# A gated graph network on eight cores: a new instruction order on every engine

## What was changed

No instruction is added or taken away. The lists of PE, ACT, DVE and POOL are written in another order from end to end, and in `h_split`, `reset_h`, `new_part` and `last_new_part` the waits are written in another order. At the start, DVE's `t_low(0)` and `first_n_lo(0)` now stand ahead of `stats1(2)`. Near the end, `conv_y(2)` stands behind the last graph's `conv_g_last`, and `conv_x2(2)` stands ahead of `add_in(19)`. The middles of the lists are left out here:

```diff
             def h_split(k):
 
                 if layer(k) == 0:
+                    pe.wait_ge(t_lo, k + 1)
+                    pe.wait_ge(t_hi, k + 1)
                     pe.wait_ge(v_hi_done, 1)
                     pe.wait_ge(v_lo_done, 1)
-                    pe.wait_ge(t_hi, k + 1)
-                    pe.wait_ge(t_lo, k + 1)
                 else:
+                    pe.wait_ge(h_lo_done, k - B + 1)
                     pe.wait_ge(h_hi_done, k - B + 1)
-                    pe.wait_ge(h_lo_done, k - B + 1)
 
...
-            warm_up(10); flip(0); warm_up(5); z_h(0); r_h(0); flip(1); unite(0); gather_hi(0); gather_lo(0)
-            r_h(1); hn(0); z_h(1); gather_hi(1); gather_lo(1); flip(2); z_p(0); r_hi(0); r_lo(0); r_hi(1)
-            new_p(0); z_p(1); gather_hi(2); r_lo(1); z_h(2); gather_lo(2); flip(3); new_p(1); hn(1)
...
-            r_h(16); r_hi(16); hn(16); r_lo(16); z_h(16); flip(18); gather_hi(17); new_p(16); gather_lo(17)
-            z_p(16); gather_hi(18); r_h(17); flip(19); r_hi(17); r_lo(17); hn(17); gather_lo(18); z_h(17)
-            new_p(17); z_p(17); flip_end(0); r_h(18); r_hi(18); r_lo(18); hn(18); gather_hi(19); gather_lo(19)
-            new_p(18); z_h(18); z_p(18); flip_end(1); hn(19); r_h(19); r_hi(19); r_lo(19); z_h(19); z_p(19)
-            new_p(19); flip_end(2); keep_up(2); conv_g(0); keep_up(1); flip_last(0); keep_up(1); flip_last(1)
-            conv_y(0); conv_g(1); conv_g(2); conv_y(1); conv_y(2); conv_g_last(1); conv_g_last(0)
-            conv_y_last(1); conv_y_last(0)
+            warm_up(10); flip(0); warm_up(5); z_h(0); r_h(0); hn(0); flip(1); gather_hi(0)
+            gather_lo(0); unite(0); r_h(1); z_h(1); gather_hi(1); gather_lo(1); r_hi(0); r_lo(0)
+            z_p(0); flip(2); r_hi(1); z_p(1); r_lo(1); new_p(0); hn(1); new_p(1); gather_hi(2)
+            flip(3); z_h(2); gather_lo(2); r_h(2); hn(2); unite(1); r_hi(2); r_lo(2); z_p(2)
+            gather_hi(3); gather_lo(3); new_p(2); r_h(3); flip(4); z_h(3); r_hi(3); z_p(3)
...
+            z_p(16); r_h(17); r_hi(17); r_lo(17); hn(17); flip(19); gather_hi(18); gather_lo(18)
+            new_p(17); z_h(17); z_p(17); flip_end(0); r_h(18); r_hi(18); gather_hi(19); r_lo(18)
+            hn(18); new_p(18); gather_lo(19); z_h(18); z_p(18); flip_end(1); r_h(19); r_hi(19)
+            hn(19); r_lo(19); z_h(19); z_p(19); flip_end(2); new_p(19); keep_up(2); conv_g(0)
+            flip_last(0); keep_up(1); flip_last(1); keep_up(1); conv_g(1); conv_g(2); conv_y(0)
+            conv_y(1); conv_g_last(1); conv_g_last(0); conv_y(2); conv_y_last(1); conv_y_last(0)
...
-            v_high(); first_n_hi(0); t_high(0); sum_adj(0, 0); first_n_hi(1); t_high(1); u_high(0); p_high(0)
-            norm1(2); first_n_hi(2); p_high(1); t_high(2); update_gate(0); reset_gate(0); norm1(3)
-            first_n_hi(3); update_gate(1); t_high(3); reset_gate(1); p_high(2); candidate(0); sum_adj(1, 0)
...
-            reset_gate(19); update_gate(19); relu_h2(0); candidate(19); copy_g(0); relu_h2(1); relu_h2(2)
-            copy_g(1); scale_y(0); copy_g(2); scale_last_h2(); scale_y(1); copy_last_g()
-            store(1)
+            v_high(); first_n_hi(0); t_high(0); first_n_hi(1); t_high(1); p_high(0); u_high(0)
+            norm1(2); p_high(1); reset_gate(0); update_gate(0); t_high(2); first_n_hi(2); norm1(3)
+            reset_gate(1); first_n_hi(3); t_high(3); candidate(0); p_high(2); update_gate(1)
...
+            reset_gate(19); update_gate(19); relu_h2(0); candidate(19); relu_h2(1); copy_g(0)
+            relu_h2(2); copy_g(1); scale_last_h2(); copy_g(2); scale_y(0); copy_last_g()
+            scale_y(1); store(1)
...
             def reset_h(k):
                 c = graph(k)
+                dve.wait_ge(r_done, k + 1)
                 dve.wait_ge(hn_ready, k + 1)
-                dve.wait_ge(r_done, k + 1)
                 nc.vector.scalar_tensor_tensor(rhn[c][:], ps_hn[:, 0:N], b_hh[:, 2:3], r_g[c][:], ALU.add,
                                                ALU.mult).then_inc(rhn_done, 1)
...
             def new_part(k):
                 a = ps_in[k % 2][:, 0:N]
+                dve.wait_ge(n_done, k + 1)
                 dve.wait_ge(z_done, k + 1)
-                dve.wait_ge(n_done, k + 1)
                 nc.vector.scalar_tensor_tensor(a, z_g[graph(k)][:], 1.0, a, ALU.subtract, ALU.mult).then_inc(zn_done, 1)
...
             def last_new_part(t):
                 a = tile(ps_in[1], t)
+                dve.wait_ge(n_done, UNITS)
                 dve.wait_ge(z_done, UNITS)
-                dve.wait_ge(n_done, UNITS)
                 nc.vector.scalar_tensor_tensor(a, tile(z_g[LAST], t), 1.0, a, ALU.subtract, ALU.mult).then_inc(zn_done, 1)
...
-            stats1(0); moments1(0); add_eps(0); norm1(0); stats1(1); moments1(1); stats1(2); add_eps(1)
-            first_n_lo(0); t_low(0); moments1(2); norm1(1); bias_rz(); add_eps(2); edges(0); negate_mean(2)
-            first_n_lo(1); t_low(1); edges(1); stats1(3); p_low(0); moments1(3); u_low(0); add_eps(3); edges(2)
-            negate_mean(3); p_low(1); first_n_lo(2); t_low(2); reset_h(0); edges(3); add_in(0); first_n_lo(3)
...
-            reset_h(17); new_h(16); add_in(17); p_low(18); conv_x2(0); new_part(17); stats2(0); new_h(17)
-            moments2(0); reset_h(18); scale2(0); negate_mean2(0); add_in(18); p_low(19); conv_x2(1)
-            new_part(18); stats2(1); new_h(18); reset_h(19); moments2(1); add_in(19); conv_x2(2); scale2(1)
-            negate_mean2(1); stats2(2); last_new_part(0); moments2(2); last_new_h(0); scale2(2)
-            last_new_part(1); negate_mean2(2); last_new_h(1); last_x2(0); last_x2(1); last_stats2(0)
-            last_stats2(1); moments2(3); scale2(3); center_last(); scale_last_h2(); result(2); copy_last_g()
-            last_result(1); last_result(0)
+            stats1(0); moments1(0); add_eps(0); norm1(0); stats1(1); moments1(1); add_eps(1)
+            t_low(0); first_n_lo(0); norm1(1); edges(0); stats1(2); first_n_lo(1); moments1(2)
+            t_low(1); add_eps(2); edges(1); bias_rz(); negate_mean(2); p_low(0); u_low(0)
+            stats1(3); moments1(3); add_eps(3); negate_mean(3); p_low(1); reset_h(0); edges(2)
...
+            new_h(16); add_in(17); p_low(18); conv_x2(0); stats2(0); new_part(17); moments2(0)
+            reset_h(18); new_h(17); add_in(18); p_low(19); scale2(0); conv_x2(1); new_part(18)
+            stats2(1); new_h(18); negate_mean2(0); moments2(1); reset_h(19); scale2(1); conv_x2(2)
+            add_in(19); stats2(2); negate_mean2(1); moments2(2); last_new_part(0); scale2(2)
+            last_new_h(0); last_new_part(1); negate_mean2(2); last_new_h(1); last_x2(0)
+            last_x2(1); last_stats2(0); last_stats2(1); moments2(3); scale2(3); center_last()
+            scale_last_h2(); copy_last_g(); result(2); last_result(1); last_result(0)
...
-            root1(0); v_low(); root1(1); root1(2); shift1_of(2); root1(3); shift1_of(3); join_h(0); join_h(1)
-            old_part(0); join_h(2); old_part(1); join_h(3); h_low(4); old_part(2); h_low(5); old_part(3)
...
+            root1(0); v_low(); root1(1); join_h(0); root1(2); shift1_of(2); root1(3); shift1_of(3)
+            join_h(1); old_part(0); old_part(1); join_h(2); join_h(3); old_part(2); h_low(4)
...
```

More of the change, by code:

```diff
@@ L385, in _ @@
             pe.wait_ge(warm_ready, 1)
-            warm_up(10); flip(0); warm_up(5); z_h(0); r_h(0); flip(1); unite(0); gather_hi(0); gather_lo(0)
-            r_h(1); hn(0); z_h(1); gather_hi(1); gather_lo(1); flip(2); z_p(0); r_hi(0); r_lo(0); r_hi(1)
-            new_p(0); z_p(1); gather_hi(2); r_lo(1); z_h(2); gather_lo(2); flip(3); new_p(1); hn(1)
-            gather_hi(3); gather_lo(3); r_h(2); unite(1); r_hi(2); r_lo(2); hn(2); z_p(2); new_p(2); r_h(3)
-            r_hi(3); flip(4); r_lo(3); z_h(3); z_p(3); gather_hi(4); hn(3); gather_lo(4); flip(5); new_p(3)
@@ L391, in _ @@
[L391 to L400, removed]
@@ L401, in _ @@
-            z_h(13); gather_hi(14); hn(13); gather_lo(14); z_p(13); flip(15); r_h(14); r_hi(14); hn(14)
-            r_lo(14); new_p(13); gather_hi(15); flip(16); new_p(14); gather_lo(15); z_h(14); z_p(14); hn(15)
-            r_h(15); r_hi(15); r_lo(15); gather_hi(16); z_h(15); gather_lo(16); new_p(15); flip(17); z_p(15)
-            r_h(16); r_hi(16); hn(16); r_lo(16); z_h(16); flip(18); gather_hi(17); new_p(16); gather_lo(17)
-            z_p(16); gather_hi(18); r_h(17); flip(19); r_hi(17); r_lo(17); hn(17); gather_lo(18); z_h(17)
@@ new lines, in _ @@
+            gather_lo(0); unite(0); r_h(1); z_h(1); gather_hi(1); gather_lo(1); r_hi(0); r_lo(0)
+            z_p(0); flip(2); r_hi(1); z_p(1); r_lo(1); new_p(0); hn(1); new_p(1); gather_hi(2)
+            flip(3); z_h(2); gather_lo(2); r_h(2); hn(2); unite(1); r_hi(2); r_lo(2); z_p(2)
+            gather_hi(3); gather_lo(3); new_p(2); r_h(3); flip(4); z_h(3); r_hi(3); z_p(3)
+            r_lo(3); hn(3); gather_hi(4); flip(5); new_p(3); gather_lo(4); z_h(4); r_h(4)
```

(94 more changed lines are left out.)

2 lines of the change are left out of this document (removed).

## The computation

```python
h = relu(layernorm(x))
A = (adj != 0)
for l in range(5):                       # gated recurrent layers
    m   = h @ weight[l]
    agg = A^T @ m
    gi, gh = agg @ w_ih.T + b_ih, h @ w_hh.T + b_hh
    r = sigmoid(i_r + h_r);  z = sigmoid(i_z + h_z)
    n = tanh(i_n + r * h_n)
    h = (1 - z) * n + z * h
x = x + h * mask
h = relu(layernorm(x))
d = (sum(adj, -1) + 1e-5) ** -0.5
x = x + d * (adj @ (d * (h @ w))) + bias # graph convolution
```

## The kernel as it stood

| | before |
|---|---|
| time, median of 3 | 82.52 us (82.41 to 82.69) |
| span of the profiled execution, slowest core | 80.2 us (cores 79.1 to 80.2) |
| granted PE clock, mean per core | 0.995 to 1.000 |
| PE busy | 75.2 us (94%) |
| DVE busy | 64.1 us (80%) |
| ACT busy | 58.7 us (73%) |
| POOL busy | 44.1 us (55%) |
| DMA moved | 4.19 MB |

### One profiled run, no edit

One profiled execution on the slowest core, in us unless ns is written; L12 is line 12 of the kernel. 1 busy time (PEld: TensorE's weight loads), 2 busy tenths in 40 slices (PEclk: granted clock), 3 DMA queues, 4 the chain that ended last, 5 costly groups with the idle time before them and its releaser, 6 DMA issues.

```text
span 80.2 us, 1910 instructions; the slowest of 8 cores (79.1 to 80.2 us)
## 1 busy us (share of the span) xinstructions
PE 75.2 (94%) x572; PEld 71.6 (89%) x572; DVE 64.1 (80%) x202; ACT 58.7 (73%) x163; POOL 44.1 (55%) x71
## 2 busy tenths in 40 slices
PE   4996899999999999999999999999999999999970
PEld 4995799989989999989999989999999999778850
DVE  0455998999689799777889799678897999998560
ACT  6143489998789879857888998879797674857810
POOL 4055518992921583614830933588763477776920
PEclk9999999999999999999999999999999999999999
DMA  0959999500000000000000000000000000000052
GB/s 13 213 124 307 280 296 306 229 8 4 0 4 0 0 0 8 4 0 0 0 0 0 8 0 0 0 0 12 0 0 0 0 0 0 0 0 8 0 189 73
DMA packets 2889, 4.19 MB, mean 52 GB/s; under 512 B 320, under 2 KB 1600, under 8 KB 2880
## 3 DMA queue, kind: packets, MB, share of 16 engines
q1 hardware_dynamic: 2736, 3.94, 16.9%
q10 hardware_dynamic: 144, 0.13, 0.5%
HBM read 3.55 MB, written 0.52 MB: 51 GB/s over the span
## 4 chain that ended last, share of the span: by engine, by line
PE 76%; DVE 10%; DMA 6%; issue 4%; SPq 2%; DVEq 0%
DMA xs<-x 6%; PE ps_p L244 6%; PE ps_p L254 6%; PE ps_t L227 5%; PE ps_t L208 3%; PE ps_in L288 3%; PE ps_in L283 3%; PE ps_z L272 3%; PE ps_in L284 3%; PE ps_r L272 3%; PE ps_hn L272 3%; PE ps_hn L273 3%; PE ps_hn L274 3%; PE ps_r L283 3%; PE ps_r L274 3%
## 5 line engine op out<-in xcount | busy, mean ns | idle before, releaser
L799 POOL TENSOR_TENSOR zh<-z_g,h 128x256 f32<-128x256 f32 x20 | 14.9, 746 | 13.2 <-ACT z_g L465 12.9
L792 POOL TENSOR_TENSOR h_lo<-h,h_hi 128x256 fp32r<-128x256 f32 x16 | 11.8, 737 | 9.3 <-ACT h_hi L453 9.2
L605 DVE SCALAR_TENSOR_TENSOR rhn<-ps_hn,wr,r_g 128x256 f32<-128x256 f32 x20 | 9.6, 481 | 1.9 <-ACT r_g L459 1.0
L459 ACT ACTIVATE r_g<-ps_r,b_rz 128x256 f32<-128x256 f32 x19 | 9.0, 474 | 2.1 <-PE ps_r L288 2.1
L465 ACT ACTIVATE z_g<-ps_z,b_rz 128x256 f32<-128x256 f32 x19 | 9.0, 475 | 2.0 <-PE ps_z L288 1.9
L612 DVE TENSOR_TENSOR ps_in<-ps_in,rhn 128x256 f32<-128x256 f32 x20 | 8.6, 428 | 1.1 <-PE ps_in L288 0.4
L470 ACT ACTIVATE ps_in<-ps_in,wr 128x256 f32<-128x256 f32 x20 | 8.9, 445 | 0.7 <-DVE ps_in L612 0.7
L618 DVE SCALAR_TENSOR_TENSOR ps_in<-z_g,ps_in 128x256 f32<-128x256 f32 x19 | 8.1, 425 | 1.4 <-ACT ps_in L470 1.3
L598 DVE TENSOR_TENSOR p_lo<-ps_p,p_hi 128x256 fp32r<-128x256 f32 x20 | 8.4, 419 | 0.7 <-ACT p_hi L449 0.6
L449 ACT ACTIVATE p_hi<-ps_p 128x256 fp32r<-128x256 f32 x20 | 7.7, 386 | 1.2 <-PE ps_p L254 0.8
L244 PE MATMUL ps_p<-edge,n_hi 128*128 128x256 f32 x40 | 8.6, 296 | 0.0
(11 more groups left out here) (148 smaller groups left out, 261.5 us busy)
## 6 DMA issues: line engine op xcount, KB each, us to landing
adjs<-adj SPq DMA_DIRECT2D x4, 256.0 KB, 6.1
adjts<-adj_t SPq DMA_DIRECT2D x4, 256.0 KB, 7.7
xs<-x SPq DMA_DIRECT2D x4, 128.0 KB, 4.3
out<-y SPq DMA_DIRECT2D x3, 128.0 KB, 1.8
wf<-w_first SPq DMA_DIRECT2D x1, 256.0 KB, 5.8
wm<-w_rest SPq DMA_DIRECT2D x1, 256.0 KB, 6.7
wt<-w_tail SPq DMA_DIRECT2D x1, 196.0 KB, 7.0
wr<-w_recur SPq DMA_DIRECT2D x1, 195.0 KB, 2.7
```

Source lines behind the costliest of these rows:

```text
L459: nc.scalar.activation(r_g[graph(k)][:], r_bank[k][:, 0:N], ACT.Sigmoid, bias=b_rz[:, 0:1]).then_inc(r_done, 1)
L605: nc.vector.scalar_tensor_tensor(rhn[c][:], ps_hn[:, 0:N], b_hh[:, 2:3], r_g[c][:], ALU.add, ALU.mult).then_inc(rhn_done, 1)
L792: nc.gpsimd.tensor_tensor(h_lo[c][:], h[c][:], h_hi[c][:].bitcast(F32), ALU.subtract).then_inc(h_lo_done, 1)
L799: nc.gpsimd.tensor_tensor(zh[c][:], z_g[c][:], h[c][:], ALU.mult).then_inc(zh_done, 1)
```

## Measured

Change in run time: +1.6%.

The changed kernel takes 84.15 us (median of 4 runs, 83.6 to 85.03) beside 82.54 us for the old one on the same chip: a ratio of 1.016, 95% interval 1.011 to 1.022. Run again later beside three variants it took 83.76 us against 82.16 us, a ratio of 1.019 (1.015 to 1.023). The change makes the kernel slower by 1.3 to 1.6 us where 0.4 us faster was forecast.

The account below looks back on a forecast made before the run. The prediction took PE to bound the kernel from 8.3 us on. From 82.52 us it took off 0.5 us for the earlier start after new waits and added 0.1 us at the end: 82.1 us, range 81.4 to 82.8 us.

Parts of the forecast that it names:

- PE is the bound from 8.3 us on: From 8.3 us PE is fully busy with unchanged work, so only an earlier start or a shorter end can help.
- With the low split of graph 0 ahead of graph 2's statistics: At the start, DVE writes the split by about 7.0 us; PE's first gate product comes up to 1.2 us earlier.
- New short waits of some 0.7 us: PE waits on graph 2's and 3's normalisation, which hang on loads and ACT; about 0.5 us of gain is left.
- The middle keeps PE full in another order: Later in the kernel, DVE and ACT, busy 8.46 and 8.57 of 10 us, have slack enough to keep PE full.
- the strongest way to the other side: Over PE's full 60 us, a dozen new 0.1 us waits give 83.0 us; chance of slower by over 0.3%: 0.18.
- The end loses 0.1 us net: Graph 2's later last product frees perhaps 0.3 us; its 0.61 us DVE result precedes the last two: 0.1 us lost.
- The swapped waits count as nothing: Waits written in another order release the same instructions at the same events, so they were counted as nothing.
- The sum: Whole kernel: 82.52 us less 0.5 us plus 0.1 us lost at the end gives 82.1 us.

## Afterwards

### Why the prediction was wrong

The main cause: in the new order PE starts half a microsecond earlier and is then held up on the way, so that at 18 us it is 0.9 to 1.0 us late, and from there PE is full for 45 us and passes the lag on. At the end graph 2's and graph 1's results are made late, so the stores leave almost together, and the last of them lands later than it need. The new first 28 us alone, in the old kernel, took 83.46 against 82.02 us. One exchange of two calls of ACT at the end of the changed kernel took it from 83.76 to 83.16 us.

Step by step, each step of the prediction in short and then what was measured:

- PE is the bound from 8.3 us on, and an order can change only the start and the end. Right from about 18 us on: the lag was 0.99 us behind `new_p(2)` and 0.98 us behind `z_p(17)`, 45 us later. Between 8.3 and 18 us the new order made PE wait. And a bound that gives nothing back carries a loss just as faithfully as a gain.
- With the low split of graph 0 ahead of graph 2's statistics, PE's first gate product moves from 8.34 to about 7.1 us, up to 1.2 us earlier. The direction was right, the size off. The 8.34 was the slowest core's; the median core began at 7.73 in the old kernel and 7.27 in the new, a gain of 0.46 us (0.53 in the repeat).
- New short waits of some 0.7 us, at the normalisations of graphs 2 and 3, leave a gain of 0.5 us. This step failed. PE went from 0.46 us early to 0.99 us late, so the new delays are 1.45 us, twice the estimate and more than the whole gain, and the largest arose elsewhere. Two things made them. First, what the split was moved ahead of was needed too: with both low splits of graph 0 moved ahead of graph 2's statistics in the old kernel, and nothing else, the sum under graph 1's root came late, POOL's root and DVE's normalisation after it, PE waited 1.2 us for the next transpose, and the kernel took 82.53 against 82.02 us. The new order does move that sum forward, but then the second shows: a normalisation of graph 1 on DVE begins 0.07 us after POOL began its join of graph 0 and takes 1.01 instead of 0.60 us. And two edge masks take 1.30 us beside another join, 0.42 us the first and 0.95 us the second, with the low split that PE needs behind them; the second mask was slow in the old kernel too (0.85 us), but stood behind that split. With the join moved away in the changed kernel, the normalisation took 0.60 us on all cores; with one mask behind the split as well, PE's lag fell from 0.89 to 0.38 us. The prediction priced each operation by its mean and never asked what POOL was doing in the same moment.
- The Trainium skill's page "SBUF — State Buffer", section "Who interferes with whom", states that VectorE and GpSimd share a pair of SBUF ports under an exclusive lock. An instruction of VectorE in a two-port mode, or with two SBUF inputs against a GpSimd instruction that reads, contends for it: whoever issues first has the pair for the whole instruction, and the other blocks. The traces agree: 1.01 against 0.60 us for the TENSOR_SCALAR on two 128x128 tiles, and, with the new end put behind the old middle, 0.72 against 0.16 us for a TENSOR_SCALAR and 0.59 against 0.15 us for an operation with two SBUF inputs, both of only two elements per partition and each ending with its POOL neighbour. They agree as well on what is not held up: the low splits of the transpose, which read one SBUF tile and a PSUM tile, took 0.41 us also when they began during a join (54 cases in five traces). One case differs, and there the measurement decides: during POOL's root, which works on two elements for 0.7 to 0.8 us, 40 splits with two SBUF inputs began and took 0.42 us, as they do alone (0.43 at most). So POOL does not hold DVE up during all of that instruction.
- The middle keeps PE full in another order. Right, as the lag stays the same for 45 us. So the strongest way to the other side that I named, a dozen new waits of 0.1 us over the 60 us, was the wrong one. Its time was nearer than my forecast, but by luck; it was given as 83.0 us, and a dozen such waits on the forecast of 82.1 us would be 83.3.
- The end loses 0.1 us net: 0.3 us freed by the later product of graph 2, and a little more lost by its result, then ahead of the last ones. This step failed as well. The last result ended 1.25 us late where the last tile of h was 0.92 us late, so 0.3 us was lost in the products and results. Little was freed, because the gathering product of the last graph, which was to start earlier, waits for DVE's scaling of its input (PE idle 0.3 us); measured from the last tile of h it starts 0.1 us earlier. The other store engine was not followed at all. ACT's scaling of graph 1 now stands behind its copy of the last gathered tile, POOL's sum behind that, and ACT's store behind that: issued at 79.12 us, beside SP's last store at 79.10, where the old kernel's ACT issued it at 76.84. The last store to land took 2.44 us from issue to landing instead of 1.72. With ACT's scaling of graph 1 put ahead of that copy, and nothing else, the kernel was 0.60 us faster, and the last store took 2.07 us.
- The swapped waits count as nothing. Right: in the old order alone they gave a ratio of 0.9988 (0.9968 to 1.0007).
- The sum counted the start as a gain under all its terms. With ACT's exchange, POOL's join of graph 0 put back behind its shifts and DVE's mask of graph 3 behind graph 2's splits, all in the changed kernel, it took 82.92 against 82.08 us: 0.8 us of the 1.6 us is left. In its trace PE is still 0.66 us late at 18 us, the last result 0.9 us late, and graph 2's last product and result are still in front of the last ones. What each of these is worth in time was not tried apart. Nor did the time settle how much of what the two front moves win reaches the end: about 0.2 us by the ratios with ACT's exchange (1.0087 against 1.0114), 0.5 us without it (1.0137 against 1.0194), all with overlapping intervals.

### What to carry to other kernels

When an engine is full for most of a kernel, follow its list to the first mark at which old and new order have done the same set of calls, and compare the times there: here that difference was unchanged 45 us later, and with the new first part alone a lag of 1.54 us came with 1.44 us of time. Before an operation is moved ahead of another on a shared helper engine, find who waits for the one that is overtaken, and look at what runs beside both: a DVE operation that starts during a POOL operation can be held up until that one ends, as 0.16 us that became 0.72 us here. And at the end, follow every store back on its own engine; the one issued last need not belong to the work that PE finishes last, and stores that leave together take longer to land (2.44 against 1.72 us here).

### What was not expected of the hardware

A tiny DVE operation is not always cheap while POOL is busy: two elements per partition took 0.72 us instead of 0.16. POOL is held up in turn: its join of 0.73 us took 0.92 us beside the edge masks. But POOL's root of two elements held up nothing, and neither did its joins hold up a DVE operation that reads one of its two tiles from PSUM. Such meetings depend on tenths of a microsecond, so two halves of one order that cost 1.4 and 2.1 us alone cost only 1.3 to 1.6 us together, in good part because the delay of the first moved the second's operations clear of POOL's (the two tiny ones took 0.16 and 0.19 us there, 1.0 us less).
